# Half of a state-space scan's decay factors in PSUM, its B rows broadcast by DMA, and a program without loops

## The edit

Four things change. The row of B is no longer spread by TensorE: ScalarE copies the 16 rows of B of a layer and chunk out of PSUM, SyncE stores them to a scratch in DRAM, and then loads each row with a DMA that broadcasts it to 128 partitions, into a ring of four buffers. Bank 0 is free by that, and the decay factors of channel half 0 go there; half 1 stays in SBUF. ScalarE now writes half 1 first, with a signal for each half, and the scan of each half waits for its own. The loop over chunks becomes Python code that is unrolled, so that semaphore values are constants; all four chunks still have 512 tokens, and tile slices such as `0:N(c)` are the full tiles. Last, SyncE's DMA starts follow the merged list. The many edits that only replace a full slice by `0:N(c)`, or a semaphore's count by the same count, are left out here.

```diff
-        b_row = sb("b_row", [P, 2, CHUNK])
+        b_row = sb("b_row", [P, B_RING, CHUNK])
...
+        b_src = moT[0:DS, :]
...
-            for name, k, *_ in first_chunk:
-                go(name, 0, k)
-            with fori(0, CHUNKS - 1) as c:
-                following = c + 1
-                for _, name, k, ahead in merged:
-                    go(name, following if ahead else c, k)
-            for _, name, k, _ in last_chunk:
-                go(name, CHUNKS - 1, k)
+            for name, c, k, _ in first_chunk():
+                go(name, c, k)
+            for chunk in range(CHUNKS - 1):
+                for _, name, c, k in merged(chunk):
+                    go(name, c, k)
+            for _, name, c, k in last_chunk(CHUNKS - 1):
+                go(name, c, k)
...
+            def m_bc(c, l):
+                sp.wait_ge(b_src_ok.sem, b_src_ok.at(c, l + 1))
+                sp.dma_start(t["b_rows"][c * LAYERS + l, :, 0:N(c)], b_src[:, 0:N(c)]).then_inc(b_stored.sem, 16)
+
+            def b_load(c, i):
+                sp.wait_ge(dbu_ok.sem, dbu_ok.at(c, max(i - B_RING + 1, 0)))
+                l, s = divmod(i, DS)
+                sp.dma_start(b_row[:, i % B_RING, 0:N(c)], t["b_rows"][c * LAYERS + l, s, 0:N(c)].partition_broadcast(P))\
+                    .then_inc(b_in[i % B_RING].sem, 16)
+
+            def m_exp(c, l):
+                sp.wait_ge(b_stored.sem, b_stored.at(c, 16 * (l + 1)))
+                for s in range(B_RING):
+                    b_load(c, l * DS + s)
+
+            def scan(c, n):
+                l, s = divmod(n, DS + 1)
+                if s and s - 1 + B_RING < DS:
+                    b_load(c, l * DS + s - 1 + B_RING)
...
             def scan(c, n):
                 l, s = divmod(n, DS + 1)
                 i = l * DS + s
-                if s == 0:
+                if s == 1:
                     pe.wait_ge(bc_v.sem, bc_v.at(c, 5 * (l + 1)))
+                    pe.wait_ge(b_src_ok.sem, b_src_ok.at(c, l + 1))
                     pe.wait_ge(sp_pos.sem, sp_pos.at(c, l + 1))
                     pe.wait_ge(sp_abs.sem, sp_abs.at(c, l + 1))
-                    spread(0, s, b_ps)
-
-                if s + 1 < DS:
-                    pe.wait_ge(b_ok.sem, b_ok.at(c, i + 1))
-                    spread(0, s + 1, b_ps)
                 if s:
                     pe.wait_ge(hc_ok.sem, hc_ok.at(c, i - 1))
-                    spread(1, DS + s - 1, c_ps)
+                    spread(c, 1, DS + s - 1, c_ps)
...
+                act.wait_ge(xp_ps.sem, xp_ps.at(c, 2 * l + 2))
+                act.wait_ge(m1_ps.sem, m1_ps.at(c, l))
+                copy(b_src[:, 0:N(c)], pm[0:DS, 1, 0:N(c)]).then_inc(b_src_ok.sem, 1)
...
-                act.wait_ge(b_ps.sem, b_ps.at(c, i + 1))
-                act.wait_ge(dbu_ok.sem, dbu_ok.at(c, max(i - 1, 0)))
-                copy(b_row[:, i % 2, :], pm[:, 0, :]).then_inc(b_ok.sem, 1)
                 act.wait_ge(scan_ok.sem, scan_ok.at(c, max(i - 1, 0)))
-                for j in range(HALVES):
-                    last = act.activation(dA[:, i % 2, j, :], dt[:, j, :], ACT.Exp, scale=A_neg[:, l, j, s:s + 1])
-                last.then_inc(dA_ok.sem, 1)
+                act.activation(dA[:, i % 2, 1, 0:N(c)], dt[:, 1, 0:N(c)], ACT.Exp, scale=A_neg[:, l, 1, s:s + 1])\
+                    .then_inc(dA1_ok.sem, 1)
+                act.wait_ge(scan0_ok.sem, scan0_ok.at(c, i))
+                act.activation(pm[:, 0, 0:N(c)], dt[:, 0, 0:N(c)], ACT.Exp, scale=A_neg[:, l, 0, s:s + 1])\
+                    .then_inc(dA0_ok.sem, 1)
...
-                dve.wait_ge(dA_ok.sem, dA_ok.at(c, i + 1))
                 dve.wait_ge(dbu_ok.sem, dbu_ok.at(c, i + 1))
                 dve.wait_ge(keep_ok.sem, keep_ok.at(c, 0))
                 dve.wait_ge(y_ps.sem, y_ps.at(c, max(i - 2, 0)))
                 dve.wait_ge(init.sem, INIT)
-                for j in range(HALVES):
-                    last = dve.tensor_tensor_scan(hs[:, i % 3, j, :], dA[:, i % 2, j, :], dBu[:, i % 2, j, :],
-                                                  state[:, l, j, s:s + 1], ALU.mult, ALU.add)
-                last.then_inc(scan_ok.sem, 1)
+                dve.wait_ge(dA0_ok.sem, dA0_ok.at(c, i + 1))
+                dve.tensor_tensor_scan(hs[:, i % 3, 0, 0:N(c)], pm[:, 0, 0:N(c)], dBu[:, i % 2, 0, 0:N(c)],
+                                       state[:, l, 0, s:s + 1], ALU.mult, ALU.add).then_inc(scan0_ok.sem, 1)
+                dve.wait_ge(dA1_ok.sem, dA1_ok.at(c, i + 1))
+                dve.tensor_tensor_scan(hs[:, i % 3, 1, 0:N(c)], dA[:, i % 2, 1, 0:N(c)], dBu[:, i % 2, 1, 0:N(c)],
+                                       state[:, l, 1, s:s + 1], ALU.mult, ALU.add).then_inc(scan_ok.sem, 1)
...
                 pool.wait_ge(du_ok.sem, du_ok.at(c, i // DS + 1))
-                pool.wait_ge(b_ok.sem, b_ok.at(c, i + 1))
+                arrived = b_in[i % B_RING]
+                pool.wait_ge(arrived.sem, arrived.at(c, 16 * (i // B_RING + 1)))
                 pool.wait_ge(scan_ok.sem, scan_ok.at(c, max(i - 1, 0)))
```

More of the change, by code:

```diff
@@ L60, with N, T, before @@
 ATT = HPG + 1
+def N(c):
+    return SIZES[c]
+def T(c):
+    return SIZES[c] // P
+def before(c):
+    return CHUNK if c == 0 else SIZES[c - 1]
+def first_tile(c):
+    return sum(SIZES[:c]) // P
 class Signal:
-    def __init__(self, sem, per):
-        self.sem, self.per = sem, per
+    def __init__(self, sem, fixed, tiled):
+        self.sem, self.fixed, self.tiled = sem, fixed, tiled
+    def per(self, c):
+        return self.fixed + self.tiled * T(c)
     def at(self, c, k):
-        return c * self.per + (k + 1)
+        return sum(self.per(i) for i in range(c)) + (k + 1)
 def build(nc, t, out):
@@ L272, in build @@
         sp_a, sp_v, du_ok = signal("sp_a", 2 * L), signal("sp_v", 5 * L), signal("du_ok", L)
-        b_ps, c_ps, b_ok = signal("b_ps", DS * L), signal("c_ps", DS * L), signal("b_ok", DS * L)
-        dA_ok, dbu_ok = signal("dA_ok", DS * L), signal("dbu_ok", DS * L)
+        c_ps = signal("c_ps", DS * L)
+        b_src_ok, b_stored = signal("b_src_ok", L), signal("b_stored", 16 * L)
+        b_in = [signal(f"b_in{r}", 16 * DS * L // B_RING) for r in range(B_RING)]
+        dA1_ok, dA0_ok, dbu_ok = signal("dA1_ok", DS * L), signal("dA0_ok", DS * L), signal("dbu_ok", DS * L)
+        scan0_ok = signal("scan0_ok", DS * L)
         scan_ok, keep_ok, hc_ok = signal("scan_ok", DS * L), signal("keep_ok", DS * L), signal("hc_ok", DS * L)
@@ L278, in build, with tiles_of, tab_of, steps @@
         m1_ps, m1_ok, m2_ps, m2_ok = signal("m1_ps", L), signal("m1_ok", L), signal("m2_ps", L), signal("m2_ok", L)
-        v_tok_ps, rms_v, rms_sq, rms_rs = signal("v_tok_ps", L), signal("rms_v", 6 * 3), signal("rms_sq", 3), signal("rms_rs", 3)
+        v_tok_ps, rms_v, rms_sq, rms_rs = signal("v_tok_ps", L), signal("rms_v", 2 * 3, 3), signal("rms_sq", 3), signal("rms_rs", 3)
         xlT_ps, xlT_ok, ff_ps, fin_v = signal("xlT_ps"), signal("xlT_ok"), signal("ff_ps"), signal("fin_v", 2)
-        x_dram = t["x"].rearrange("(c n p) d -> p c n d", p=P, n=TILES)
-        out_dram = out.rearrange("(c n p) d -> p c n d", p=P, n=TILES)
+        def tiles_of(rows, c):
+            return rows.rearrange("(n p) d -> p n d", p=P)[:, first_tile(c):first_tile(c) + T(c), :]
+        def tab_of(c):
+            return t["tab"][:, :, first_tile(c) * P:first_tile(c) * P + N(c)]
         e_dram = t["experts"].rearrange("(n q) p w f -> p n q w f", q=PER)
[L285 to L294, removed]
-        norm = "ln_var ln_std ln_norm ln_turn ln_T"
[L297 to L306, removed]
+        def steps(c, names, k=0, scale=1.0):
+            return [(name, c, k, scale * COST[name] * N(c) / CHUNK) for name in names.split()]
+        def row(c, name, count):
+            return [(name, c, n, COST[name] * N(c) / CHUNK) for n in range(count)]
+        norm = "ln_var ln_std ln_norm ln_turn ln_T"
         rms = "rms_sum rms_squares rms_std rms_out"
@@ L309, in build, with end0, router @@
         end_m = "y_end y_copy y_turn y_gate m_out m_outT m_w1 m_gelu1 m_w2 m_gelu2 v_turn " + rms
-        states = steps(start_m, 0, FIRST) + row("scan", DS + 1) + steps(end_m, 0, MIDDLE)
-        states += steps("m_turn m_T " + start_m, 1, MIDDLE) + [(name, DS + 1 + n, w) for name, n, w in row("scan", DS + 1)]
-        states += steps(end_m, 1, LAST) + steps(rms + " final", LAYERS, LAST)
+        def end0(c):
+            return steps(c, "res_T x1") + steps(c, norm, 1)
+        def router(c):
+            return steps(c, "fr_logit fr_softmax") + row(c, "fr_gate", 4) + steps(c, "fr_turn fr_T")
@@ new lines, in ffn_steps, with start0, layer0 @@
+        def ffn_steps(c):
+            return row(c, "ffn", E1) + steps(c, "ffn_out")
+        def start0(c):
+            return steps(c, norm) + row(c, "qk", 2 * GROUPS) + row(c, "v", 2)
+        def layer0(c):
+            scores = row(c, "att", ATT * T(c) + 3)
+            tops = row(c, "rt_top", 5)
+            out = steps(c, "rt_logit")
```

(108 more changed lines are left out.)

408 lines of the change are left out of this document (202 added, 206 removed).

## The program it belongs to

```python
def step(h, inp):
    dt_t, B_t, C_t, u_t = inp
    dA = jnp.exp(dt_t[..., None] * A)
    dBu = dt_t[..., None] * B_t[:, None, :] * u_t[..., None]
    h = dA * h + dBu
    y = jnp.einsum('bds,bs->bd', h, C_t)
    return (h, y)
```

## Baseline

| | |
|---|---|
| time, median of 3 | 1766.83 us |
| profiled execution | 1777.29 us, span 1775.5 us, 19,157 instructions |
| busy: TensorE, VectorE, ScalarE, GpSimd | 1304.2, 1298.6, 629.1, 440.7 us (73%, 73%, 35%, 25%) |
| mean granted TensorE clock | 0.798 |
| instruction queues (q8 and q14) | 0.85 MB and 0.45 MB |
| one expert weight load, 192 KB, issue to landing | 2.3 us |
| GpSimd's dBu waiting for ScalarE's copy of B | 183.4 us in all |

### Profiler output for the unedited kernel

How to read it: one execution, slowest core, us unless ns; L and a number is a source line. 1 busy time by engine, 2 the same in 40 slices (tenths; PEclk the granted TensorE clock), 3 DMA queues, 4 the chain that set the end, 5 groups by cost and what they waited for, 6 DMA issues and landing times.

```text
span 1775.5 us, 19157 instructions
## 1 busy us (share of the span) xinstructions
PE 1304.2 (73%) x5865; PEld 718.5 (40%) x5865; DVE 1298.6 (73%) x2016; ACT 629.1 (35%) x1374; POOL 440.7 (25%) x208
## 2 busy tenths in 40 slices
PE   5999955789677965689857885578867796755354
PEld 3774422357333421347533432245633442232132
DVE  4457759955699658985589866995679976892794
ACT  1322233344443324325344223334544333332441
POOL 3000007600143003820044001760024200440340
PEclk9559977896689976996679996789769997756556
DMA  5002200000001210000001110000000110000000
GB/s 185 1 1 61 65 24 1 24 1 1 1 18 37 56 46 0 24 1 1 1 5 36 45 48 24 1 1 1 1 1 27 41 58 6 1 1 0 0 0 6
DMA packets 29067, 37.81 MB, mean 21 GB/s; under 512 B 5568, under 2 KB 27616, under 8 KB 28320
## 3 DMA queue, kind: packets, MB, share of 16 engines
q1 hardware_dynamic: 26848, 35.46, 6.7%
q10 hardware_dynamic: 2112, 1.05, 0.2%
HBM read 35.45 MB, written 1.05 MB: 21 GB/s over the span
## 4 chain that ended last, share of the span: by engine, by line
issue 35%; PE 26%; DVE 20%; POOL 10%; ACT 5%; DVEq 1%; POOLq 0%; ACTq 0%
DVE hs L1331 10%; POOL dBu L1479 6%; PE pa L606 3%; PE pa L403 3%; PE pa L473 3%; PE pm L634 2%; POOL kT L1451 2%; PE pm L641 2%; PE pm L661 1%; PE pa L501 1%; DVE yT L1272 1%; DVE rot L1164 1%; DVE rot L1173 1%; POOL qT L1451 1%; PE pm L652 1%
## 5 line engine op out<-in xcount | busy, mean ns | idle before, releaser
L1331 DVE TENSOR_TENSOR_SCAN hs<-dA,state,dBu 128x512 f32<-128x512 f32 x256 | 399.9, 1603 | 24.2 <-ACT dA L899 17.2
L1479 POOL TENSOR_TENSOR dBu<-du,b_row 128x1024 f32<-128x1024 f32 x128 | 333.6, 2606 | 249.7 <-ACT b_row L741 183.4
L690 PE MATMUL pm<-bc_p,w_sel_bc 96*128 96x512 bf16 x256 | 113.9, 462 | 264.8 <-DVE hs L1341 200.9
L899 ACT ACTIVATE dA<-dt,w_a_neg 128x512 f32<-128x512 f32 x256 | 170.1, 713 | 47.3 <-DVE hs L1331 45.7
L741 ACT ACTIVATE b_row<-pm 128x512 f32<-128x512 f32 x128 | 76.1, 595 | 303.0 <-PE pm L690 254.3
L690 PEld LDWEIGHTS pm<-bc_p,w_sel_bc 96*128 96x128 bf16 x256 | 27.9, 110 | 379.3 <-DVE hs L1341 271.2
L825 ACT ACTIVATE rot<-pa 128x512 f32<-128x512 f32 x132 | 78.8, 597 | 286.1 <-PE pa L571 277.1
L661 PE MATMUL pm<-w_ident,hs 128*128 128x128 f32 x1024 | 168.5, 320 | 0.0
L1341 DVE TENSOR_TENSOR hs<-hs,pm 128x1024 f32<-128x1024 f32 x128 | 156.3, 1221 | 5.8 <-PE pm L690 1.4
L661 PEld LDWEIGHTS pm<-w_ident,hs 128*128 128x128 f32 x1024 | 151.4, 168 | 19.9 <-issue 10.8
L1164 DVE SCALAR_TENSOR_TENSOR rot<-rot,pa 128x512 f32<-128x512 f32 x132 | 90.2, 683 | 69.7 <-ACT rot L825 69.5
(11 more groups left out here) (252 smaller groups left out, 1979.9 us busy)
## 6 DMA issues: line engine op xcount, KB each, us to landing
ring<-in_experts SPq DMA_DIRECT2D x128, 192.0 KB, 2.3
tab<-in_tab SPq DMA_DIRECT2D x4, 1024.0 KB, 4.8
xin<-in_x SPq DMA_DIRECT2D x4, 256.0 KB, 2.8
w_expert_w<-in_expert_w SPq DMA_DIRECT2D x1, 1024.0 KB, 7.0
out_y<-fin ACTq DMA_DIRECT2D x4, 256.0 KB, 3.1
w_wq<-in_wq SPq DMA_DIRECT2D x1, 512.0 KB, 3.8
w_wk<-in_wk SPq DMA_DIRECT2D x1, 512.0 KB, 4.6
w_sel_moe<-in_sel_moe SPq DMA_DIRECT2D x1, 512.0 KB, 6.2
```

What stands on the lines that cost most here:

```text
L690: pe.matmul(pm[:, bank, :], sel_bc[:, row:row + 1].to_broadcast([n, P]), bc_p[:, :], start=True, stop=True)\
L899: last = act.activation(dA[:, i % 2, j, :], dt[:, j, :], ACT.Exp, scale=A_neg[:, l, j, s:s + 1])
L1331: last = dve.tensor_tensor_scan(hs[:, i % 3, j, :], dA[:, i % 2, j, :], dBu[:, i % 2, j, :], state[:, l, j, s:s + 1], ALU.mult, ALU.add)
L1479: alone(dbu_ok, c, i + 1, pool.tensor_tensor(dBu[:, i % 2, :, :], du[:, :, :], b_row[:, i % 2, :].unsqueeze(1).to_broadcast([P, HALVES, CH ...
```

## Expected

The prediction took VectorE to set the pace inside the scans. From 1766.8 us it subtracted 59 for the scans' stretch and 14 for B by DMA, giving 1694 us, range 1645 to 1745.

## Timing with the edit

Faster: a run takes 4.0% less time than it did.

The changed kernel takes 1700.11 us (median of four runs, 1696.91 to 1712.11) against 1768.34 us for the kernel before in the same comparison: a ratio of 0.9601, 95% interval 0.9563 to 0.9640. That is 68 us or 4.0% faster, six microseconds from the forecast.

The account below looks back on a forecast made before the run.

Parts of the forecast that it names:

- Scans, 59 us: VectorE's scans: a PSUM operand lets them run beside GpSimd's dBu; 70% of 84 us of stretch removed, 59 us.
- That channel half 0, the first scan of a state, meets most of the stretch: Scans of a state, read from the last chunk: half 0, its decay in PSUM, meets most of the 84 us stretch.
- That the second scan inherits a part where q and k are formed: Scans where GpSimd also forms rotated q and k: the second scan inherits part of the stretch; no separate size.
- B by DMA, 14 us: Spreading B: DMA removes 57 us of TensorE matmuls and 76.1 us of copies; a quarter of the matmuls counts, 14 us.
- Unrolling, nothing: Chunk loop: bodies seem fetched at every pass already (1.30 MB for 19,157 instructions), so unrolling costs about nothing.
- Loads of B in SyncE's queue: SyncE's in-order queue: 256 KB loads land in about 3 us; if stuck behind expert loads, time is near 1820 us.

## Review

### Why the prediction was nearly right

The forecast was 1694 us and 1700 was measured. The main cause of the measured outcome is that the scan which coincides with GpSimd's dBu no longer has two operands in SBUF. With that one operand put back into SBUF and all else of the change kept, the kernel took 1770.0 us, against 1701.3 with it in PSUM and 1772.5 before the change. The Trainium skill, page "SBUF — State Buffer", section "SBUF: two separate sides", says that VectorE and GpSimd share a pair of ports under an exclusive lock, which a VectorE instruction needs when it has two SBUF inputs and the GpSimd instruction beside it reads SBUF. With that rule the traces agree: a scan with two SBUF operands lost 1.11 us of the 1.30 that it overlapped with dBu, and none of 128 scans with one in PSUM took over 1.284 us. With both operands in SBUF and GpSimd's dBu cut to 8 columns of each half, the first scan of a state ran at its median again, 1.280 us on average in place of 1.712.

That the total came so near is in part luck. The forecast took 59 us for the scans and 14 us for B's new way, 73 in all. Measured were 69 us and 2.5 us, so one term was about 10 us too small and the other about 11 too large.

**Scans, 59 us: the mechanism was right, and the size too small.** The prediction took 84 us of stretch (the time by which scans are longer than their median) from the means and counted 70% as removed. Measured in the same way the stretch fell from 84 us to 18, so by 66 us, or 78%. Putting the operand back cost 69 us by the medians, and 63 us in the profiled executions from the first x1 (the tokens plus the attention's output) to the end, where all the scans are, so a microsecond of stretch was about a microsecond of the kernel.

**That channel half 0, the first scan of a state, meets most of the stretch: barely so, and made up for.** That step was read from the last chunk, where it holds well (29 us on first scans, 2 on second ones). Over the whole kernel before, 45 us lay on first scans and 41 on second ones, each against its own median. Half of the 41 us lay on 21 second scans beside GpSimd's additions for the rotated q and k. The first scan, with two operands in SBUF, held these additions up until they reached into the second one: they took 2.17 us in the median, as here in the kernel before, beside a pair of scans.

```profile
712.54 3.41 DVE L1331 TENSOR_TENSOR_SCAN hs<-dA,state,dBu 128x512 f32<-128x512 f32 x2
...
712.71 2.17 POOL L1451 TENSOR_TENSOR qT<-rot 128x512 f32<-128x512 f32 x1 [3.72 <-DVE rot L1020]
```

With the first scan reading PSUM they took 1.26 us and were nearly done when the second scan began. These 21 scans lost 20.3 us before and 2.9 after.

**That the second scan inherits a part where q and k are formed: there is a remainder, but not there.** 18 us remain on the second scan, 15 of them on 12 scans that meet dBu alone, as this one of the last chunk in the changed kernel:

```profile
1601.23 2.34 POOL L1560 TENSOR_TENSOR dBu<-du,b_row 128x1024 f32<-128x1024 f32 x1 [1.25 <-DVE hs L1412]
1602.15 2.50 DVE L1412 TENSOR_TENSOR_SCAN hs<-dA,state,dBu 128x512 f32<-128x512 f32 x1
```

With the two scans swapped, so that the one with its operand in PSUM runs second, the stretch was 54 us, 36 more, and the kernel took 1741.2 us, 40 more. The number of operands in PSUM was the same; what differs is which of the two scans meets GpSimd.

**B by DMA, 14 us: this step failed.** The prediction let a quarter of the 57 us of TensorE's freed matmuls count, without naming a wait that they end. All of the change but the PSUM operand, so B's way by DMA, the unrolling and the split signals together, was worth 2.5 us, from 11 faster to 1 slower. TensorE and ScalarE did become less busy (1304 to 1276 us and 629 to 573 us in the kernel with that operand in SBUF), but VectorE's 1299 us stayed, and it paces the states: in the last chunk, at nearly the same granted clock, that kernel took 299.8 us and the kernel before 300.0. TensorE's busy time fell by 28 us and not by 57, at a lower granted clock (0.784 against 0.798 in the profiled executions, and below the kernel before in every run); with the two scans swapped it fell by 59 us, at 0.802. Whether B's way would gain more at an equal clock stays open. The wait for B, 183 us on GpSimd before, was not a cost of that size: when B came by DMA, GpSimd waited 237 us for VectorE's scan, since dBu needs the buffer that this scan frees. B's DMA matters as what makes the gain possible, because it empties the PSUM bank that the decay factors take.

**Unrolling, nothing: right in the time, for an incomplete reason.** The prediction argued from the fetched bytes that the loop's bodies were already read anew at every pass. That fits: with the chunk loop unrolled and nothing else changed, the instruction queues moved 1.12 MB for 17,547 instructions, against 1.30 MB for 19,157 before. But the trace shows a loop edge that does cost: ScalarE started 3 us later and then loaded a table, and the next chunk's x1 came 4.5 us later. Unrolled alone, the kernel took 1775.1 us against 1772.5, with an interval of 5 us faster to 8 slower, so these edges don't show in the time.

**Loads of B in SyncE's queue: right.** They landed in 3.2 us each in the median, as against the forecast of about 3, and GpSimd's dBu waited for none of them by the trace.

### What to carry to other kernels

When two engines seem to work side by side, compare the mean of an instruction with its median and look at what its neighbour does in the long ones: 84 us of lost time stood here in busy time, where no list of waits names it. One operand in PSUM was enough to set these scans free of GpSimd, and it belongs on the instruction that overlaps with GpSimd; the change with it on the other scan was worth 31 us in place of 71. Count the overlaps in every stage, as the one stage that was read here was not like the rest. Work taken from engines that wait for the pacing engine made room here, and hardly any time.

### What was not expected of the hardware

GpSimd is held up too. Its additions for the rotated q and k of the attention, 128 x 512 each, overlap with the first scan of a state. With the change kept but both operands of that scan in SBUF (busy us, mean ns of one, idle before with its releaser):

```profile
L1521 POOL TENSOR_TENSOR kT<-rot 128x512 f32<-128x512 f32 x16 | 30.1, 1882 | 10.5 <-DVE rot L1092 10.3
L1521 POOL TENSOR_TENSOR qT<-rot 128x512 f32<-128x512 f32 x16 | 27.8, 1740 | 101.5 <-DVE rot L1092 101.5
```

And in the changed kernel:

```profile
L1521 POOL TENSOR_TENSOR kT<-rot 128x512 f32<-128x512 f32 x16 | 20.3, 1267 | 10.7 <-DVE rot L1092 10.5
L1521 POOL TENSOR_TENSOR qT<-rot 128x512 f32<-128x512 f32 x16 | 20.2, 1264 | 102.5 <-DVE rot L1092 102.5
```

They became 0.5 to 0.6 us shorter, though nothing of theirs was changed. As told above, that also spared the second scan.

TensorE's granted clock falls differently over the attention from one execution to the next. The window from 50 to 125 us holds the first chunk's attention, whose instructions are the same in every kernel here, and the mean granted clock there was 0.55 in the kernel before, 0.50 (the level of 1.2 GHz all through) in the changed kernel with half 0 in SBUF, 0.65 in the first trace of the changed kernel, 0.57 in the second, and 0.78 with the scans swapped. The first x1 came at 228.3, 230.3, 217.9, 223.0 and 210.8 us in the same order. So one trace can be 10 to 20 us off before the first scan runs. Of the 12 us by which the two profiled spans (80 us apart) differ more than the medians (68 apart), 10 arise there.
